# A chain of three LoRA layers and an attention layer on one core: transposes of the identity during the first loads, the first tiles in another order, two weight splits moved, and an earlier rounding in the last turn

**Profile.** The page is one execution under the profiler, slowest core; times in us unless marked ns, Lnnn a source line. Parts: engine busy times, 40 slices in busy tenths (PEclk is TensorE's granted clock), DMA queues, the critical chain, the costliest instruction groups (busy, mean ns, idle before and its releaser), DMA issues.

```text
span 1381.5 us, 26756 instructions
## 1 busy us (share of the span) xinstructions
PE 1359.2 (98%) x7308; PEld 1154.0 (84%) x7308; DVE 1019.5 (74%) x2600; ACT 804.3 (58%) x1887; POOL 451.7 (33%) x478
## 2 busy tenths in 40 slices
PE   6999999999999999999999999999999999999998
PEld 5788888887888888888888888888888888888887
DVE  5532345978788887888788878888887888888886
ACT  4731334465656567766656677666656775655654
POOL 2100000355222226643333266332223652222221
PEclk9999999999999999999999999999999999999999
DMA  8311214273333344333333544333334443333321
GB/s 261 113 61 35 80 46 127 73 269 117 78 78 78 78 139 129 110 89 78 76 76 76 140 134 117 81 87 82 80 84 143 132 104 95 76 76 76 76 54 31
DMA packets 146901, 135.94 MB, mean 98 GB/s; under 512 B 92817, under 2 KB 111633, under 8 KB 146577
## 3 DMA queue, kind: packets, MB, share of 16 engines
q1 hardware_dynamic: 128192, 84.92, 22.4%
q0 software_dynamic: 11264, 32.77, 10.2%
q10 hardware_dynamic: 7376, 17.45, 3.4%
HBM read 118.15 MB, written 16.91 MB: 98 GB/s over the span
## 4 chain that ended last, share of the span: by engine, by line
PE 87%; DVE 5%; issue 4%; ACT 3%; DMA 1%; ACTq 0%; DVEq 0%
PE bank L1462 17%; PE wide L1533 14%; PE tail L1500 14%; PE tail L1593 11%; PE wide L1494 7%; PE wide L449 4%; PE bank L1483 3%; PE wide L517 3%; PE bank L449 3%; PE tail L449 2%; PE wide L569 2%; PE bank L517 1%; ACT prT L1669 1%; PE tail L1559 1%; PE bank L569 1%
## 5 line engine op out<-in xcount | busy, mean ns | idle before, releaser
L1677 ACT ACTIVATE pr<-pr,nm,q_scale 128x640 f32<-128x640 f32 x256 | 236.2, 923 | 91.8 <-DVE nm L1863 90.1
L1860 DVE CUSTOM_DVE_ANT_0 pr<-wide,bias 128x640 f32<-128x640 f32 x256 | 210.1, 821 | 85.5 <-issue 85.4
L1500 PE MATMUL tail<-prT,vt 128*128 128x512 f32 x960 | 250.7, 401 | 1.2 <-DVE prT L1839 1.2
L1259 POOL TENSOR_TENSOR tick<-tick 128x1 f32<-128x1 f32 x126 | 32.2, 256 | 563.4 <-PE wide L1533 502.3
L1500 PEld LDWEIGHTS tail<-prT,vt 128*128 128x128 f32 x960 | 172.8, 188 | 35.4 <-DVE prT L1839 2.5
L1593 PE MATMUL tail<-woT,oT 128*128 128x512 f32 x768 | 198.3, 402 | 1.5 <-DVE oT L1884 1.4
L1839 DVE TENSOR_TENSOR prT<-wide,prT 128x1024 fp32r<-128x1024 f32 x128 | 156.8, 1225 | 54.3 <-ACT prT L1669 50.3
L1669 ACT CAST prT<-wide 128x1024 fp32r<-128x1024 f32 x128 | 129.9, 1015 | 67.0 <-PE wide L1494 35.7
L1593 PEld LDWEIGHTS tail<-woT,oT 128*128 128x128 f32 x768 | 137.1, 188 | 34.0 <-issue 7.3
L1533 PE MATMUL wide<-kT,qT 128*128 128x320 f32 x512 | 161.7, 316 | 0.8 <-DVE mx L1860 0.5
L1533 PE MATMUL wide<-kT_low,qT 128*128 128x320 f32 x512 | 158.2, 309 | 0.0
(11 more groups left out here) (250 smaller groups left out, 2520.5 us busy)
## 6 DMA issues: line engine op xcount, KB each, us to landing
w_ring<-pair_weights SPq DMA_DIRECT2D x80, 256.0 KB, 4.3
k_raw<-k_pages SPq DMA_DIRECT2D x512, 32.0 KB, 2.8
v_raw<-v_pages SPq DMA_DIRECT2D x512, 32.0 KB, 1.8
spread<-one_over_denominators ACTq DMA_DIRECT2D x32, 512.0 KB, 4.6
xTb<-x_transposed POOLq DMA_DIRECT2D x31, 512.0 KB, 4.7
rope<-rope_tables SPq DMA_DIRECT2D x31, 256.0 KB, 2.7
out<-y POOLq DMA_DIRECT2D x31, 256.0 KB, 4.1
w_raw<-w_gate_up SPq DMA_DIRECT2D x10, 512.0 KB, 3.3
```

Of the source, the lines that this page charges most:

```text
L1500: last = nc.tensor.matmul(tail[g][:, :], vt[v_part][:, j, g * D:(g + 1) * D], prT[p_part][:, j, :], start=(j == v_part == p_part == 0), st ...
L1677: ac.activation(pr[h][:, :], pr[h][:, :], ACT.Exp, bias=nm[:, h:h + 1], scale=q_scale[:, 0, head(h)], accum_out=den[:, h:h + 1]).then_inc( ...
L1860: v.tensor_tensor_reduce(halves(pr[h][:, :]), scores, halves(bias[:, :]), 1.0, -3.0e38, ALU.add, ALU.max, mx[:, h:h + 1]).then_inc(s_sfree, 1)
```

**Starting point.**

- median of 3 runs: 1381.57 us (1380.79 to 1383.98)
- the profiled execution, its span: 1383.11 us, 1381.5 us
- PE busy: 1359.2 us, 98% of the span
- DVE, ACT, POOL busy: 1019.5, 804.3 and 451.7 us (74%, 58%, 33%)
- memory traffic: 98 GB/s over the span

**Reference program.**

```
x = x + gated_mlp_lora(x)        # F = 1376 features, one adapter of rank 16 per pair of samples, SCALE 0.5
x = x + linear_lora(x, L1)       # 512 -> 512, bias, adapter and scale per half of the batch
x = x + linear_lora(x, L2)       # 512 -> 512, bias, one adapter per sample, scale 2
x = x + attention(x)             # 32 query heads, 8 key heads, D = 128, 512 cached keys + 128 new ones per sample

gate = x W_gate^T + 0.5 (x A_g^T) B_g^T ;  up = x W_up^T + 0.5 (x A_u^T) B_u^T
act  = silu(gate) * up ;  down = act W_down^T + 0.5 (act A_d^T) B_d^T
attention: q, k, v = x Wq^T, x Wk^T, x Wv^T ; rmsnorm and rope on q and k ; scores over cache + new keys,
           keys past the cached length masked ; softmax ; o = probs v ; o Wo^T
```

**Change tried.** Four edits.

1. PE transposes the 128x128 identity 60 times (`awake(60)`) before its first product. It waits for the identity (third count of `s_const`) there, and no longer ahead of the linear layers. The result goes to a part of `wide[1]` that `lora_a` overwrites later.
2. The first tiles are reordered. PE does `lora_b(0, 0)` between `main(1, 0)` and `main(1, 1)`; its wait for adapter weights asks only for the two gathers of its half. ACT and DVE split the weights of tile 2 right after the adapter's A, no longer after the first silu; DVE masks two blocks of adapter rows ahead of the first two `low_b`.
3. In POOL's first turn two of the last four `low_weights` (chunks 18 and 19) go to its second turn, behind the load of the next sample's x; there they wait until DVE has rotated the first heads.
4. In the last turn PE begins the transposes into `wide[0]` when head 6 is masked, no longer head 7; ACT rounds them ahead of the last exponential and stores the shares after rounding the second piece; DVE makes the first low part ahead of the reciprocals.

```diff
@@ tensor engine, gate and up
                 def lora_b(j, c):
                     i, tile = b_chunk(j)
-                    if j == B_TILES[i][0] and c == 0:
+                    if j == 0:
+                        pe.wait_ge(s_blo, 2 * c + 2)
+                    elif j == B_TILES[i][0] and c == 0:
                         pe.wait_ge(s_blo, (i + 1) * (B // 2))
...
+                def awake(times):
+                    for i in range(times):
+                        nc.tensor.transpose(wide[1][:, 0:P], ident[:, :], ident[:, :])
+
+                pe.wait_ge(s_const, 3)
+                awake(60)
                 main(0, 0)
                 main(0, 1)
                 lora_a()
                 main(1, 0)
+                lora_b(0, 0)
                 main(1, 1)
-                lora_b(0, 0)
                 lora_b(0, 1)
@@ scalar engine (the vector engine's list has low_gate_up at the same places)
+                high_gate_up(2)
                 for n in range(2):
                     high_b(n)
                 high_t()
...
                 for j in range(FT):
                     high_silu(j)
-                    if j + 2 < FT:
+                    if 0 < j < FT - 2:
                         high_gate_up(j + 2)
@@ gpsimd, a turn
+            if left:
+                pool.wait_ge(s_step, u * NSTEP + TURNED)
+                low_weights(0, *left)
...
-                low_weights(own, first + KT, first + 2 * KT)
+                low_weights(own, first + KT, LEFT[0] if first_turn else first + 2 * KT)
+        LEFT = (NCHUNK - 2, NCHUNK)
...
-            turn(0, 1, 3, None, 2)
+            turn(0, 1, 3, None, 2, left=LEFT)
@@ tensor engine, a turn with a back
-                pe.wait_ge(s_sfree, u * HP + HP + FIRST)
+                pe.wait_ge(s_sfree, u * HP + (HP if front else HP - 1) + FIRST)
                 probs_wide(0, 0)
+                if not front:
+                    pe.wait_ge(s_sfree, u * HP + HP + FIRST)
                 probs_wide(0, 1)
@@ scalar engine, the turn before the last, and the last
+                    if h == HP - 1 and not ahead:
+                        high_probs(0, 0, n)
                     exponential(h)
...
+            elif back:
+                high_probs(0, 1)
+                store_shares()
@@ vector engine, a turn with a back
             if back:
+                if not front:
+                    low_probs(0, 0)
                 shares()
-                low_probs(0, 0)
+                if front:
+                    low_probs(0, 0)
```

More of the change, by code:

```diff
@@ L584, in fourth_quarter @@
                     layer_quarter(5, 3, w2_hl, True).then_inc(s_grp, 1)
-                pe.wait_ge(s_const, 3)
                 for layer, (a_part, w_part_of, b_part) in enumerate(((a1_hl, w1_hl, b1_hl), (a2_hl, w2_hl, b2_hl))):
@@ L981, in _ @@
                 last.then_inc(s_alo, 1)
-                for n in range(2):
-                    low_b(n)
+                low_gate_up(2)
                 for c in range(2):
@@ L986, in _ @@
                         mask_a_rows(c, w)
+                    if c == 0:
+                        for n in range(2):
+                            low_b(n)
                     for w in range(2):
@@ L1298, in split_values, with turn @@
             nc.gpsimd.tensor_tensor(vt[1][:, :, :], v_raw[:, :, :], vt[0][:, :, :], ALU.subtract).then_inc(s_vs, 1)
-        def turn(pair, b, n, share, then_x, extra=None, rest_low=None):
+        def turn(pair, b, n, share, then_x, extra=None, rest_low=None, left=()):
             u = unit(pair, b)
@@ L1665, in high, with high_probs @@
                 ac.copy(dst, src).then_inc(s_high, 1)
-            def high_probs(g, w):
+            def high_probs(g, w, u=u):
                 act.wait_ge(t_full[w], u * G + g + 1)
@@ L1713, in turn @@
                 rest.token(2)
-            if back:
+            if back and front:
                 high_probs(0, 0)
@@ L1717, in turn @@
                 high_probs(0, 1)
+            elif back:
+                high_probs(0, 1)
+                store_shares()
+            if back:
                 act.wait_ge(j_full, u + 1)
```

**Estimate beforehand.** PE, busy 98% of the span, bounds the kernel, so only its waits and slow clock can move the time. 7.2 + 2.2 + 0.7 = 10.1 us, taken from the 1381.57 us median, gives 1371.5 us; range 1369.5 to 1378.6 us.

**Effect.** The edit saved 0.56% of the run time.

| | before | after |
|---|---|---|
| median of 4 runs, us | 1382.03 (1380.79 to 1383.98) | 1374.82 (1374.6 to 1374.93) |
| ratio to before | | 0.9944 [0.9932, 0.9956] |
| profiled execution, its span, us | 1383.11, 1381.5 | 1374.93, 1373.3 |

The changed kernel is faster by 7.2 us in the medians and by 8.2 us between the two profiled executions. The forecast was 1371.5 us: right in its direction and inside its range, but 3.3 us too low.

A forecast was written before the change was run, and what follows sets the result against it.

The forecast's parts named there:

- the four places named: PE's waits: first operands split (11.8 us), low weights of tile 2 (2.3), low parts in attention (1.2, 1.4), last masked score (0.93).
- Term 1: Start of the program: 60 transposes raise PE's clock and reordered tiles remove the wait at tile 2; 7.2 us gained.
- The three parts: At the start: 3.0 us from a full-speed first group, 2.3 from the wait at tile 2, 1.9 from slow matmuls behind it.
- That the transposes lift the clock: Before the first product: 60 transposes bring PE to 2.4 GHz, so its 24 matmuls take 5.47 us, 3.0 us gained.
- Term 2: First turn of attention: moving two POOL chunks frees DVE's held rope instruction; 2.2 us gained, bounds 0.9 and 2.2.
- the lower bound: First turn of attention: 0.9 us gained if the moved chunks hit a DVE instruction, costing one chunk, 1.3 us.
- Term 3: Last turn: transposes and rounding start before head 7 is masked; 0.7 us gained, bounds 0.3 and 0.93.
- The cost that the prediction named: Last turn: denominators stored and spread 1.2 us later, so ACT's rounding starts 0.4 us later than before.
- First (the clock stays low): Program start: transposes leave the clock low, end at 14.9 us and delay the first product 3.1 us; 1377.6 us, chance 0.25.
- Second (the clock rises and is lost again): Program start: PE stands 1.6 us after the transposes and loses the clock, 3.0 us missing; 1374.5 us, chance 0.09.
- Third (33 us of transposes): Program start: unpipelined transposes at half clock hold the first product until 35 us; 1397 us, chance 0.04.

**Why the prediction was right, and where it was 3.3 us off.**

**What bounds the kernel.** Right: every microsecond gained lies where PE waited or ran at half clock, at the four places named.

**Term 1, predicted 7.2 us, measured 6.8.** The three parts were 3.0, 2.3 and 1.9; measured 2.81, 2.29 and 1.70. The 60 transposes end at 10.2 us, the lower end of the 10.2 to 11.3 worked out (at 10.5 to 11.5 in four other executions); the first group behind them takes 5.71 us. ACT could begin to split the load of tile 2 at 24.49 us (24.5 worked out), the first half of tile 0 was ready when ACT reached its silu, and nothing became late in its place. Most of the 0.4 us too many come from two views laid side by side: 8.49 and 7.33 us are lengths in the timeline, to the end of the last matmul, while 5.47 us is a step of the chain, from start to start. From start to start the slow groups took 8.33 and 7.17 us, so 2.9 and 1.7 us were there to be gained, not 3.0 and 1.9. Two steps were incomplete as well. The parts were added as if they were independent. Alone, the transposes gain nothing (ratio 1.0016): the masks become late, and the mean clock of all eleven executions lies below 1.000; I had found nothing that would be late next only because the second edit, which moves the masks, stood in the same sum. And the 1.9 us behind the wait are lost in only some of the executions of before.

**That the transposes lift the clock: right.** The starts go from 0.21 to 0.11 us apart with nothing but transposes on PE, and then the first group runs at full speed. The Trainium skill ("TensorE: Matmul & The Clock Gate", Part 4: PE-mode transpose) says that the full clock does not engage for them, since they do not count as PE-busy in the same way; the traces here do not agree, and the measurement decides. In the changed kernel they are worth 1.9 us, less than the 3.0 taken: without them the first group there takes 7.27 us, while the 8.49 us of before were the longest of the executions without transposes (7.80 to 8.26 us in four other traces).

**Term 2, predicted 2.2 us, measured 1.2: the term that was mis-sized.** Between 55.95 and 332.09 us the gain grew from 6.8 to 7.95. The held rope instruction was freed as described. The step that failed is the value taken between the bounds 0.9 and 2.2. The condition of the lower bound was written down ("if they hit a DVE instruction as the keys did") and it held: L1834 took 1.20 us, not 0.17, in the list ahead of the probabilities that PE waits for. Moving the chunks two steps later gives that back: 1.0 us, so the 2.2 us were there, and the chunks took 1.0 of them. I had looked for a large victim; the victim has ten columns. The Trainium skill ("SBUF — State Buffer", Who interferes with whom) lists `tensor_scalar` among the operations that can take the port pair shared with GpSimd, under conditions on their operands, and says that whoever issues first has the pair for the whole instruction and the other is blocked. The trace agrees: L1834 begins at 319.49 us under POOL's second chunk and ends at 320.69 us, the chunk at 320.66. That rule would have spoken for the lower bound, without settling it: the `tensor_scalar` just ahead, L1833 on 128x10 f32, took 0.16 us where the two chunks meet. That the port is the cause is the account of the Trainium skill; what the runs show is that L1834 is short again when no chunk runs beside it.

**Term 3, predicted 0.7 us, measured 0.67** (7.51 to 8.18). That it fits so closely is partly luck: over the five profiled executions with this edit the gain runs from 0.4 to 0.85 us, within the bounds 0.3 and 0.93. The cost that the prediction named is there too: ACT waits 0.67 us for the denominators before the rounding at 1358.65 us.

**Between.** From the first output to the last score the gain shrinks from 7.95 to 7.51 us, in small steps over the turns. No edit touches these turns. From the last score of the second turn to the last of all, it was 1009.22 us before and 1009.66 after; but six profiled executions in which attention is that of the kernel before lie between 1009.17 and 1009.75 us there, so these 0.4 us are within what unchanged code varies.

**The base.** The sum of 10.1 us was made on an execution of 1383.11 us, whose clock fell behind the wait, and was then taken from a median of 1381.57, which is near the 1381.92 of the executions in which it did not. For these the 1.9 us behind the wait were not there to be gained. Against the profiled execution the forecast is 1.9 us too good (10.1 against 8.2: 0.4 in term 1, 1.0 in term 2, 0.4 between); the other 1.5 us are the step from 1383.11 to 1381.57. Two bounds of the range do not come out of their terms: the least gain is 7.2 + 0.9 + 0.3 = 8.4 us, so 1373.2 and not 1373.7 us, and 0.8 below 1371.3 is 1370.5, not 1369.5; the measured time lies inside either way.

**The rivals.** First (the clock stays low): wrong, since the transposes ended at 10.2 us and not at 14.9. Second (the clock rises and is lost again): wrong for 60, though PE did stand 1.69 us as it supposed, and right for 20 transposes, where it stood 5.86. Third (33 us of transposes): wrong, 8.35 us for the 60, 0.139 each.

**What to carry to other kernels.**

A list that is sped up at its head runs into the next late thing: before crediting a gain at the start, walk the list and ask for each wait how much room it had, since here the masks had less than 3 us of room, and in one execution without transposes none. When work of GpSimd is moved, look up every instruction of VectorE that will run beside it, the tiny ones too, and weigh them by what waits behind them and not by their own length. And when a profile holds a stretch at the low clock, find out whether the median run has it before that stretch is counted as gain.

**What the runs showed of the hardware.**

- 60 float32 transposes of 128x128, one behind the other, took 8.35 to 9.64 us, their starts first 0.21 us apart and then 0.11. In these first microseconds the column of the granted clock reads 1.00 at either pace: the record of the clock in these traces begins only where the pace rises (at 5.1 us in the changed kernel, at 17.7 before). So at the start of a program the pace, not the column, tells the level.
- The level held over 1.69 us without work in front of the first product, and fell within 5.86 us, there behind twenty transposes of which only the last had come at the faster pace. After the same 2.30 us wait at tile 2 it fell in some executions and not in others.
- A VectorE instruction of 128x10 (0.17 us) took 1.20 us beside a GpSimd tensor_tensor of 128x512, and ended 0.03 us after it; with the same GpSimd work begun 0.1 us behind its end it took 0.17 us again.
